# Masked attention on one core: exponentials written twice, the maximum folded in another order, and a block's sums scaled and added by VectorE in one step

**Profiler page.** The page is one execution under the profiler, slowest core; times in us unless marked ns, Lnnn a source line. Parts: engine busy times, 40 slices in busy tenths (PEclk is TensorE's granted clock), DMA queues, the critical chain, the costliest instruction groups (busy, mean ns, idle before and its releaser), DMA issues.

```text
span 825.2 us, 16196 instructions
## 1 busy us (share of the span) xinstructions
PE 814.1 (99%) x6662; PEld 806.4 (98%) x6662; DVE 718.0 (87%) x1029; ACT 367.7 (45%) x466; POOL 310.1 (38%) x246
## 2 busy tenths in 40 slices
PE   8999989999999999999999999999999999999997
PEld 8989989999999999999999999999999999999997
DVE  6744799988898989898998989898898989898998
ACT  6533034344354444344444445354443545453374
POOL 0001314344343444343443435343443435443432
PEclk9999999999999999999999999999999999999999
DMA  8487212112112011211112021112121120112110
GB/s 289 125 270 266 80 57 67 52 46 64 52 46 66 20 60 51 64 53 58 52 49 62 22 76 39 59 52 65 47 64 46 41 75 21 59 53 77 46 40 26
DMA packets 50663, 58.95 MB, mean 71 GB/s; under 512 B 4640, under 2 KB 40096, under 8 KB 50592
## 3 DMA queue, kind: packets, MB, share of 16 engines
q1 hardware_dynamic: 50320, 57.69, 22.7%
q10 hardware_dynamic: 272, 0.26, 0.1%
HBM read 44.76 MB, written 13.17 MB: 70 GB/s over the span
## 4 chain that ended last, share of the span: by engine, by line
PE 95%; DVE 3%; DMA 1%; issue 1%; ACT 0%; POOL 0%; SPq 0%; POOLq 0%; DVEq 0%
PE s_ps L713 44%; PE o_ps L749 14%; PE o_ps L736 14%; PE o_ps L737 13%; PE v_ps L426 5%; PE e_ps L426 3%; PE s_ps L736 1%; PE s_ps L749 1%; PE s_ps L737 1%; DMA stage<-in_xT 1%; DVE ring L782 0%; DVE top L795 0%; DVE v_lo L357 0%; PE m_ps L468 0%; DVE top L799 0%
## 5 line engine op out<-in xcount | busy, mean ns | idle before, releaser
L713 PE MATMUL s_ps<-q_in,k_hi 128*128 128x256 f32 x2048 | 373.4, 282 | 2.2 <-DVE ring L782 2.2
L713 PEld LDWEIGHTS s_ps<-q_in,k_hi 128*128 128x128 f32 x2048 | 315.8, 188 | 2.4 <-DVE ring L782 2.4
L713 PE MATMUL s_ps<-q_in,k_lo 128*128 128x256 f32 x1024 | 288.6, 282 | 0.0
L1129 POOL MEMSET ring<- 128x1024 f32 x128 | 121.7, 955 | 403.0 <-PE o_ps L749 324.3
L1078 ACT ACTIVATE ring<-ring 128x1024 f32<-128x1024 f32 x126 | 133.8, 1062 | 274.8 <-DVE ring L832 274.3
L736 PE MATMUL o_ps<-v_hi,p_hi 128*128 128x258 f32 x960 | 233.9, 282 | 0.0
L737 PE MATMUL o_ps<-v_lo,p_hi 128*128 128x256 f32 x960 | 233.8, 281 | 0.0
L782 DVE COPY_PREDICATED ring<-mask_in,s_ps 128x1024 f32<-128x1024 uint8 x128 | 170.8, 1335 | 56.5 <-PE s_ps L713 56.0
L713 PEld LDWEIGHTS s_ps<-q_in,k_lo 128*128 128x128 f32 x1024 | 192.5, 188 | 0.0
L1137 POOL TENSOR_TENSOR p_lo<-ring,p_hi 128x1024 fp32r<-128x1024 f32 x62 | 151.7, 2448 | 93.3 <-ACT p_hi L1086 93.3
L736 PEld LDWEIGHTS o_ps<-v_hi,p_hi 128*128 128x128 f32 x960 | 181.4, 189 | 0.0
(11 more groups left out here) (145 smaller groups left out, 638.4 us busy)
## 6 DMA issues: line engine op xcount, KB each, us to landing
mask_in<-in_mask SPq DMA_DIRECT2D x128, 128.0 KB, 2.1
self_values<-e_out SPq DMA_DIRECT2D x16, 260.0 KB, 2.7
stage<-in_mxT SPq DMA_DIRECT2D x8, 512.0 KB, 4.8
queries<-q_out SPq DMA_DIRECT2D x16, 256.0 KB, 3.1
q_raw<-queries SPq DMA_DIRECT2D x16, 256.0 KB, 2.8
e_in<-self_values SPq DMA_DIRECT2D x15, 260.0 KB, 2.7
mx_in<-in_mx SPq DMA_DIRECT2D x15, 256.0 KB, 2.7
y_rows<-in_x SPq DMA_DIRECT2D x15, 256.0 KB, 2.7
```

Of the source, the lines that this page charges most:

```text
L713: last = nc.tensor.matmul(s_ps[:, j % 2, QB * k:QB * (k + 1)], a[:, c, at], q_in[:, b % 2, h, c], start=(n == 0), stop=(n == len(steps) - 1))
L1129: nc.gpsimd.memset(ring[:, slot], MASKED).then_inc(slot_filled, 1)
```

**Old kernel.**

| what | before |
|---|---|
| median of 3 executions | 829.03 us |
| the profiled execution's own time | 827.0 us |
| its span | 825.2 us |
| TensorE matmul busy | 814.1 us (99%) |
| VectorE busy | 718.0 us (87%) |
| ScalarE busy | 367.7 us (45%) |
| GpSimd busy | 310.1 us (38%) |
| granted TensorE clock, mean | 0.999 |

**Task.**

```python
lQ = masked_x @ Wlq;  lK = x @ Wlk;  lV = x @ Wlv + blv
gQ = masked_x @ Wgq;  gK = mean(x) @ Wgk;  gV = mean(x) @ Wgv + bgv
es = masked_x @ Wes;  eV = masked_x @ Wev + bev
local = where(adj, lQ @ lK.T * scale, -1e9);  glob = gQ @ gK.T * scale
m  = maximum(max(local, axis=1), maximum(glob, es))
le, ge, ee = exp(local - m), exp(glob - m), exp(es - m)
denom = sum(le) + ge + ee
res = le/denom @ lV + ge/denom * gV + ee/denom * eV
out = layernorm(x + maximum(res, masked_x))
```

**Patch.**

- Both ends of an exponential: ScalarE now writes exp(score - maximum) first into the high part p_hi, rounded, and then again in place into the ring. Before, it wrote the ring and copied the ring into p_hi. Low parts wait for both.
- Maximum of a block: the running maximum of the first seven groups is folded from 1024 to 512 columns before the last group is masked (fold_early); the last group is then taken in by two halves of 512 columns, and the result folded to 256.
- Block sums: VectorE takes each of the two 257-column sums from PSUM, scales it and adds the self part in one step (take_part), ahead of the mask of the block's third group. Before, ScalarE scaled them into SBUF, and VectorE added the self part one group later.
- First block's end: group 8 is masked before the search of the maximum and group 9 right after it; VectorE's order for groups 8 to 11 is written out. TensorE makes scores 0 to 11 and then weighs groups 0 and 1.
- Prologue: the second x stage comes in halves, values rotate over three PSUM places, with the idle e_ps as the third, and the third stage's low parts are made by halves.

```diff
+        def made_values(i, k):
+
+            return v_ps[:, i % 3, place(k)] if i % 3 < 2 else e_ps[:, k % 2, D * (k // 2):D * (k // 2 + 1)]
+
         def in_places(i):
-            return v_ps[:, i % 2].rearrange("p (m n) d -> p n m d", m=2)
+            if i % 3 == 2:
+                return e_ps[:].rearrange("p m (n d) -> p n m d", d=D)
+            return v_ps[:, i % 3].rearrange("p (m n) d -> p n m d", m=2)
 
         def in_pairs(a):
...
-                half = slice(QB * n, QB * (n + 1))
-                sp.dma_start(stage[:, 0, :, half], xs[:, 0, :, half]).then_inc(first_staged[n], 16)
+            for n in range(4):
+                half = slice(QB * (n % 2), QB * (n % 2 + 1))
+                sp.dma_start(stage[:, n // 2, :, half], xs[:, n // 2, :, half]).then_inc(first_staged[n], 16)
             weights = {3: [(wlq[:], square("WlqT"), lqk_in), (wlk[:], square("WlkT"), lqk_in)],
...
+            for n in range(2):
+                act.wait_ge(first_staged[2 + n], 16)
+                for c in range(DC):
+                    nc.scalar.activation(k_hi[:, c, LW + QB * n:LW + QB * (n + 1)], stage[:, 1, c, QB * n:QB * (n + 1)], ACT.Copy,
+                                         accum_out=x_sum[:, c, 1 + (NL - 1) * n:2 + (NL - 1) * n]).then_inc(second_high, 1)
+            for i in range(2, NL):
                 keys_high(i)
-                if i >= AHEAD:
-                    values_high(i - AHEAD)
+                values_high(i - AHEAD)
...
-            for c in range(DC):
-                dve.wait_ge(key_hi, DC + c + 1)
-                nc.vector.tensor_tensor(k_lo[:, c, LW:2 * LW], stage[:, 1, c], k_hi[:, c, LW:2 * LW], ALU.subtract).then_inc(second_low, 1)
             nc.vector.tensor_reduce(x_sum[:, :, 0], stage[:, 0], AX, ALU.add).then_inc(first_summed, 1)
+            for n in range(2):
+                half = slice(QB * n, QB * (n + 1))
+                at = slice(LW + QB * n, LW + QB * (n + 1))
+                dve.wait_ge(second_high, DC * (n + 1))
+                nc.vector.tensor_tensor(k_lo[:, :, at], stage[:, 1, :, half], k_hi[:, :, at], ALU.subtract).then_inc(second_low, 1)
...
-                    if i == 1:
-                        pe.wait_ge(second_low, DC)
+                    if i == 2:
+                        pe.wait_ge(third_low, 1)
                     if i > 1:
                         pe.wait_ge(key_lo, i - 1)
-                    if i > 1:
-                        pe.wait_ge(v_lo_done, i - 1)
+                    if i > 2:
+                        pe.wait_ge(v_lo_done, i - 2)
                 for k in tiles:
                     if i == 0 and k == LT // 2:
                         pe.wait_ge(first_low, 2)
+                    if i == 1 and k % (LT // 2) == 0:
+                        pe.wait_ge(second_low, 2 * k // LT + 1)
                     at = slice((LT * i + k) * P, (LT * i + k + 1) * P)
-                    last = product(v_ps[:, i % 2, place(k)], lambda c: k_hi[:, c, at], lambda c: k_lo[:, c, at],
+                    last = product(made_values(i, k), lambda c: k_hi[:, c, at], lambda c: k_lo[:, c, at],
                                    lambda c: wlv_hi[:, c], lambda c: wlv_lo[:, c])
                 if LT - 1 in tiles:
                     last.then_inc(v_made, 1)
...
-                        pe.wait_ge(part_taken, QT * c)
+                        pe.wait_ge(part_added, QT * c)
...
 
-            for t in range(GB + 1):
+
+            for t in range(LAG_PV + 2):
                 scores(t)
-            scores(GB + 1)
-            for t in range(LAG_PV, NG):
+            for p in range(2):
+                weigh_all(p)
+            for t in range(LAG_PV + 2, NG):
...
+            def fold_early(c):
+                dve.wait_ge(top_steps, TOPS * c + GB - 2)
                 nc.vector.tensor_tensor(top[:, 0:2 * QB], top[:, 0:2 * QB], top[:, 2 * QB:4 * QB],
                                         ALU.max).then_inc(top_steps, 1)
-                dve.wait_ge(top_steps, TOPS * c + GB)
+
+            def fold_max(c):
+
+                g = GB * (c + 1) - 1
+                dve.wait_ge(masked, g + 1)
+                for n in range(2):
+                    dve.wait_ge(top_steps, TOPS * c + GB - 1 + n)
+                    nc.vector.tensor_tensor(top[:, 0:2 * QB], top[:, 0:2 * QB], ring[:, g % RING, halves[n]],
+                                            ALU.max).then_inc(top_steps, 1)
+                dve.wait_ge(top_steps, TOPS * c + GB + 1)
                 nc.vector.tensor_tensor(top[:, 0:QB], top[:, 0:QB], top[:, QB:2 * QB], ALU.max).then_inc(top_steps, 1)
 
             def find_max(c):
...
                     dve.wait_ge(half_hi_ready, HALVED.index(g) + 1)
+                    dve.wait_ge(half_exp_done, HALVED.index(g) + 1)
                     low_columns(g, halves[0], half_lo_ready)
                     dve.wait_ge(hi_ready, g + 1)
+                    dve.wait_ge(exp_done, g + 1)
                     low_columns(g, halves[1], lo_ready[g % 2])
                 else:
                     dve.wait_ge(hi_ready, g + 1)
+                    dve.wait_ge(exp_done, g + 1)
...
-            def add_part(c):
-                dve.wait_ge(part_taken, QT * (c + 1))
+            def take_part(c):
+                dve.wait_ge(pv_done, GB * (c + 1))
                 dve.wait_ge(base_made, QT * (c + 1))
-                nc.vector.tensor_tensor(total[:], total[:], e_in[:, :, ES:ES + OW], ALU.add).then_inc(part_added, 1)
+                if c > 0:
+                    dve.wait_ge(normed, QT * c)
+                for t in range(QT):
+                    nc.vector.scalar_tensor_tensor(total[:, t], o_ps[:, t, 0:OW], part_w[:, c % 2, t, 0:1], e_in[:, t, ES:ES + OW],
+                                                   ALU.mult, ALU.add).then_inc(part_added, 1)
...
             for t in range(NG):
                 i = t % GB
-                if t == GB:
-                    mask_scores(t)
-                    shift_scores(0)
-                    shift_scores(1)
-                    low_parts(0)
+                if GB <= t < LAG_PV + 2:
                     continue
                 if i == GB - 1 and t > 2 * GB:
                     shift_scores(t - GB)
+                if i == GB - 1:
+                    fold_early(t // GB)
+                if (e := first_of(t, GB + LAG_PV)) is not None:
+                    take_part(e)
                 mask_scores(t)
                 if i == GB - 1:
-                    running_max(t)
                     fold_max(t // GB)
+                    if t == GB - 1:
+                        mask_scores(GB)
                     find_max(t // GB)
-                if GB < t < 2 * GB - 1:
+                if LAG_PV + 2 <= t < 2 * GB - 1:
                     shift_scores(t - GB + 1)
                 if 2 * GB <= t and i < GB - 1:
                     shift_scores(t - GB)
                 if i == GB - 1:
                     spread_max(t // GB)
-                if t == GB + 1:
+                if t == GB - 1:
+                    mask_scores(GB + 1)
+                    shift_scores(0)
+                    shift_scores(1)
+                    low_parts(0)
+                    mask_scores(GB + 2)
                     low_parts(1)
-                if LAG_EXP + 2 <= t < NG - 1 and (t - LAG_EXP) % 2 == 1:
+                    shift_scores(2)
+                    mask_scores(GB + 3)
+                    running_max(GB + 1)
+                    shift_scores(3)
+                    running_max(GB + 2)
+                    shift_scores(4)
+                    low_parts(3)
+                    running_max(GB + 3)
+                if LAG_EXP + 5 <= t < NG - 1 and (t - LAG_EXP) % 2 == 1:
                     low_parts(t - LAG_EXP)
...
                 act.wait_ge(half_shifted, n + 1)
-                nc.scalar.activation(s[:, halves[0]], s[:, halves[0]], ACT.Exp).then_inc(half_exp_done, 1)
-                act.wait_ge(half_exp_done, n + 1)
                 if g > 1:
                     act.wait_ge(pv_done, g - 1)
-                nc.scalar.activation(hi[:, halves[0]], s[:, halves[0]], ACT.Copy).then_inc(half_hi_ready, 1)
+                nc.scalar.activation(hi[:, halves[0]], s[:, halves[0]], ACT.Exp).then_inc(half_hi_ready, 1)
+                nc.scalar.activation(s[:, halves[0]], s[:, halves[0]], ACT.Exp).then_inc(half_exp_done, 1)
                 act.wait_ge(shifted, g + 1)
+                nc.scalar.activation(hi[:, halves[1]], s[:, halves[1]], ACT.Exp).then_inc(hi_ready, 1)
                 nc.scalar.activation(s[:, halves[1]], s[:, halves[1]], ACT.Exp).then_inc(exp_done, 1)
-                act.wait_ge(exp_done, g + 1)
-                nc.scalar.activation(hi[:, halves[1]], s[:, halves[1]], ACT.Copy).then_inc(hi_ready, 1)
...
             def exponentials(g):
+
                 act.wait_ge(shifted, g + 1)
+                if g > 1:
+                    act.wait_ge(pv_done, g - 1 if g < NG - 2 else g - END_HIGH + 1)
 ```

(80 more changed lines are left out.)

**Forecast.** TensorE was taken as the bound, only its waits able to shrink: 0.7 us (prologue) plus 1.8 us (block 0 to 1), less some 0.5 us at boundaries, gave 827.0 us, 8 times in 10 between 825.0 and 829.4.

**After the run.** Run time went up by 2.9%.

The changed kernel takes 852.96 us (median, 850.68 to 853.26) against 829.21 us for the kernel before in the same comparison: a ratio of 1.0289, 95% interval 1.0273 to 1.0305. It was forecast at 827.0 us. The profiled execution took 852.97 us, with a span of 851.2 us against 825.2 us.

The account below looks back on a forecast made before the run.

Parts of the forecast that it names:

- VectorE comes to it only after its additions, which end at 435.11 us: Block boundary: VectorE turns to the scaled sums in PSUM only once its additions end, at 435.11 us.
- the two steps: Block boundary: VectorE takes both sums from PSUM at about 0.45 us each, ending near 436.0 us.
- the sum of the forecast: Whole kernel: 0.7 + 1.8 = 2.5 us won, less some 0.5 us at the boundaries.
- the fold's shift: Change from block 0 to 1: the first fold (0.69 us) before group 7's mask moves everything behind it by 0.4 us.
- at most 0.1 us of loss at a boundary: Block boundaries: taking the sums on VectorE fits, or costs 0.1 us or less at each of 14.
- The deadline: Block boundary: TensorE wants the PSUM banks of the sums near 436.2 us.
- The strongest counter-case: VectorE 0.3 us later or PSUM reads longer; 0.4 us stall at 14 boundaries, 832 us; slower by over 0.3%: 0.10.
- The end of block 0: Change from block 0 to 1: masking group 8 before the maximum's search removes about 1.8 of TensorE's 2.2 us wait.
- The prologue's waits on v_lo and k_lo: Prologue: third PSUM set removes 0.4 us on v_lo, halving the second stage about 0.3 us on k_lo; 0.7 together.
- The wait on p_hi: Last block's first group: the 0.6 us wait on the high part moves to the low parts, with no gain.

**Why the prediction was wrong.**

The forecast was 827.0 us, between 825.0 and 829.4 us, and the kernel took 852.96 us.

**Main cause.** Two parts of the change meet. The first fold of a block's maximum was moved ahead of the last group's mask, where it overlaps GpSimd's 2.4 us subtraction of a low part; both of its operands and the subtraction's are in SBUF. It then takes 1.78 us at the median instead of 0.69. VectorE loses the idle time it had, so the next block's first maximum meets more of the next subtraction (2.28 us instead of 1.41 at the median), and VectorE comes 1.07 us later than before to the sums in PSUM. Since VectorE alone now takes them, TensorE waits: 16.5 us over 14 boundaries, and 47.18 us for a block instead of 45.93. With only the fold put behind the mask the kernel took 834.5 us and TensorE waited 2.7 us for the sums; with only GpSimd's subtraction held until the maximum was folded, 831.1 us; with only the sums given back to ScalarE, 828.0 us. The kernel before with these two moves alone took 854.0 us; with the sums' move alone 832.0 us, with the fold's move alone 831.9 us.

**The step that failed: "VectorE comes to it only after its additions, which end at 435.11 us".** This was the time at which VectorE would turn to the sums. I took it from the trace of before and left it unchanged, though the change moves an instruction in VectorE's order in every block. In the changed kernel the additions end at 446.29 us, where TensorE's scores of that group start at 443.32 us: 2.97 us into the group. Before, they ended 1.90 us into it (435.11 against 433.21 us). The difference, 1.07 us, and the 0.2 us that the two steps cost even without it (below) make up the 1.25 us by which each block is longer (1.07 + 0.2 us). In the sum of the forecast the boundaries stood at some 0.5 us; from the first weighing of block 1 to that of block 14 the changed kernel lost 18.6 us. I worked out the fold's shift for the first block only (0.4 us), and with its undisturbed duration; GpSimd does no subtraction there, so that block could not show it.

**The first boundary was not read.** I read VectorE's arrival at one later boundary. At the first one the trace of before already has the overlap: the maximum takes 2.28 us beside GpSimd's subtraction, and the additions end at 159.54 + 0.87 = 160.41 us, 0.12 us before TensorE's first matmul of block 1 at 160.53 us. Two steps of 0.88 us in all do not fit there (start us, us, instruction; rows of VectorE, GpSimd and TensorE):

```profile
157.34 2.28 DVE L792 TENSOR_TENSOR top<-ring 128x1024 f32<-128x1024 f32 x1
159.54 0.87 DVE L877 SCALAR_TENSOR_TENSOR e_in<-g_val,part_w,e_in 128x257 f32<-128x257 f32 x2
...
156.14 2.40 POOL L1137 TENSOR_TENSOR p_lo<-ring,p_hi 128x1024 fp32r<-128x1024 f32 x1 [3.05 <-ACT p_hi L1086]
...
160.53 0.28 PE L736 MATMUL o_ps<-v_hi,p_hi 128*128 128x258 f32 x1
```

With the sums alone moved to VectorE, TensorE waited 0.85 us at this boundary; in the changed kernel 2.29 us.

**The boundary without the collision: the duration right, the loss too small.** Two steps were put at about 0.9 us; they took 0.88 us. I expected at most 0.1 us of loss at a boundary; with the sums alone moved it was about 0.2 us at twelve of 14, and 3.1 us in all from block 1 to block 14. The deadline was read too late: TensorE's first matmul into the banks started at 436.09 us, not near 436.2 us. So the forecast would have been too low without the collision as well: with only the fold put behind the mask, the kernel's 834.5 us lie above the 829.4 us. In that kernel's profile block 1 begins 1.6 us later than before, block 2 another 1.7 us (TensorE's clock was lower after the first wait), and then each block some 0.2 us.

**The strongest counter-case was the right one, too small.** It said that VectorE comes 0.3 us later than read, with 0.4 us of stall at each boundary and 832 us. VectorE came 1.07 us later, and the stall was 1.25 us. It gave no reason why VectorE should be late.

**The end of block 0: right, and then given back.** The 2.18 us wait on TensorE's side, for VectorE's mask, fell to 0.22 us: 2.0 us won where 1.8 us were forecast. The prologue's waits on v_lo and k_lo did vanish. But a wait of 1.5 us on a low part came at 156 us. The kernels with only the fold, only the sums or both moved do not have it, so it comes from the exponentials, the prologue or the first block's order; which of them was not separated. With the sums left to ScalarE, the rest of the change comes to 0.9993 of the kernel before (0.9984 to 1.0003), that is to nothing measurable, where 2.5 us were expected. In that kernel's profile block 1 begins 1.36 us earlier than before in spite of a wait of 1.34 us on the same low part: by this estimate 2.7 us were won and half of them given back.

**The last block: wrong.** The wait on p_hi, the high part, was to move to the low parts with no gain. It grew from 0.57 to 3.19 us. The fold to 256 columns, which stands on the way to it, began 0.2 us after a subtraction and took 2.50 us instead of 0.42, and these 2.1 us are most of the growth:

```profile
812.56 2.50 DVE L835 TENSOR_TENSOR top<-top 128x256 f32<-128x256 f32 x1
...
812.35 2.44 POOL L1175 TENSOR_TENSOR p_lo<-ring,p_hi 128x1024 fp32r<-128x1024 f32 x1 [3.06 <-ACT ring L1132]
```

With only the fold put behind the mask the wait did move as forecast: none on p_hi was left, and one of 0.45 us on a low part stood in its place.

**The sum of the loss**, by the first weighing of each block in the profiled executions, after minus before: 2.1 us at block 1; 4.9 at block 2, with 1.3 us of stall and the other 1.5 us at a lower clock after the long first wait; then 12 blocks to 20.7 at block 14; 23.6 at the last; and 26.0 at the end of the span.

On overlap, the Trainium skill's page "SBUF — State Buffer", section "Who interferes with whom", states that a VectorE instruction with two SBUF inputs contends with a GpSimd instruction that reads SBUF, and not with one that only writes it. These traces agree on the first half: the folds and maxima stretch beside the subtraction, which reads SBUF. The section "SBUF: two separate sides" of the same page of the Trainium skill calls the shared port pair an exclusive lock: whichever starts first has it for the whole instruction. The rows agree within 0.13 us: the fold, 0.69 us long when alone, ended 0.56 us after GpSimd, and the maximum, 1.21 us long when alone, 1.08 us after it.

**What to carry to other kernels.**

Where an instruction of VectorE is moved, lay it beside GpSimd's instructions at its new time: if both read from SBUF and VectorE's has two inputs there, count it as starting when GpSimd ends. An arrival time read from the old trace holds only if nothing ahead of it on that engine moves, and it is to be read at the first boundary too. Two moves that cost 0.4% and 0.5% alone cost 3.2% together, because one used up the slack (VectorE's spare time before TensorE needs the banks) that the other needed: sum the slack over the engine's whole order, not part by part.

**What the runs showed of the hardware.**

Beside GpSimd's subtraction, VectorE's instructions with an operand in PSUM were not stretched. In the changed kernel GpSimd subtracted from 442.01 to 444.41 us; VectorE's subtraction of the maximum, whose second operand lies in PSUM, ran inside that time and took 1.20 us as elsewhere, the maximum right after it, with both inputs in SBUF, 2.26 us:

```profile
442.11 1.20 DVE L865 TENSOR_TENSOR ring<-ring,spread 128x1024 f32<-128x1024 f32 x1
```

A longer wait of TensorE can cost more than itself. After the 2.29 us wait at block 1, and again after the 3.19 us one in the last block, the granted clock fell to its lower level of 1.2 GHz for a while. The windows of the changed kernel (from:to us, length, busy us of each engine with counts, granted clock, DMA share, GB/s):

```profile
163.00:167.00 4.00, 4.00 (x26) 4.00 (x24) 4.00 (x4) 0.00 (x0) 0.00 (x0) 0.64 0.35 99
...
819.00:823.00 4.00, 3.74 (x18) 3.71 (x19) 3.93 (x6) 3.67 (x6) 0.00 (x0) 0.57 0.01 4
823.00:827.00 4.00, 4.00 (x36) 4.00 (x35) 4.00 (x4) 2.08 (x3) 0.76 (x1) 1.00 0.00 0
```

In 4 us at a mean clock of 0.64 there were 26 matmuls where 36 fit at full clock. The waits of 1.04 to 1.50 us brought no such drop, and neither did the 2.18 us wait of the kernel before. The length of the wait alone does not decide: in the kernel before with the fold and the sums both moved, a wait of 2.00 us at 112 us was followed by a drop, one of 2.04 us at 164 us was not; and the same 2.00 us wait with the fold alone moved was not either.
